# Splitting an expert's weights in place on ScalarE and VectorE, with the token gathers moved

## The diff under test

Each expert's W1 and W3 are loaded into a staging area of their own, and split slice by slice into the tiles in use: in the LAST chunk, as soon as the hidden step of a slice is through, ScalarE writes its high part and VectorE its low part. GpSimd splits only the two pieces of W2, straight into the tile in use, after the last product of the expert before. The second set of weights and the DMA copies are gone. The gathers of token rows are moved: FIRST of the next expert goes out behind the scatters of FIRST, SPARE and LAST behind the scatters of SPARE and LAST of the expert before. In the first part, the one-hot tiles that turn slots into a table of tokens are made by VectorE with three wide operations per batch, where GpSimd made 32 small ones; two of the table's products and its reading come later in the first expert.

```diff
         small_in = sem("small_in")
         ctx_in_sem = sem("ctx_in")
-        stage_in = [sem(f"stage_in{n}") for n in range(NSTAGE)]
+        stage_in = [sem(f"stage_in{n}") for n in range(NPIECE)]
         zeros_set = sem("zeros_set")
...
+        def piece_stage(e, n):
+
+            if e == 0:
+                m = n % UPS
+                return stage_up[:, m % 2 * KD + m // 2, :].rearrange("p (f c) -> p f c", c=P if m == n else D)
+            return stage_down[:, (n - UPS) * KF // 2:(n - UPS + 1) * KF // 2, :]
+
+        def slice_use(f, h):
+            return w13_use[:, f, h, :, :, :].rearrange("p v k c -> p (v k) c")
+
+        def slice_stage(f):
+            return stage_up[:, :, f * P:(f + 1) * P]
+
+        def mark(eng, b):
+
+            def along(x, n):
+                return x.unsqueeze(2).to_broadcast([P, KJ, n])
+
+            lo, by_id = hot_lo[b % 2], hot_id[b % 2]
+            eng.tensor_tensor(lo[:, :, :], iota_h[:, :].unsqueeze(1).to_broadcast([P, KJ, P]),
+                              along(at[:, b, 0, :], P), ALU.is_equal).then_inc(hot_ready, 1)
+            eng.tensor_tensor(by_id[:, :, :], iota_h[:, 0:ET].unsqueeze(1).to_broadcast([P, KJ, ET]),
+                              along(at[:, b, 1, :], ET), ALU.is_equal).then_inc(hot_ready, 1)
+            eng.wait_ge(hot_ready, 3 * b + 2)
+            by_k = by_id[:, :, :].rearrange("p (k j) c -> p k j c", k=TOP_K)
+            eng.tensor_tensor(by_k, by_k,
+                              token_v[:, b, :].unsqueeze(1).unsqueeze(3).to_broadcast([P, TOP_K, J, ET]),
+                              ALU.mult).then_inc(hot_ready, 1)
 
         block = ctx.enter_context(nc.Block())
 
@@ -430,19 +457,22 @@
                 sp.dma_start(xs[:, b * J:(b + 1) * J, :],
                              x[b].rearrange("(p j) d -> p j d", j=J)).then_inc(x_in[b], 16)
 
-            def load_piece(e, n, first=False):
-
-                if not first:
-                    sp.wait_ge(w_ready, NPIECE * e + n - NSTAGE + 1)
-                sp.dma_start(stage[n % NSTAGE][:, :] if n < 4 else
-                             stage[n % NSTAGE][:, :].rearrange("p (k d) -> p k d", d=D),
-                             piece_src(e, n)).then_inc(stage_in[n % NSTAGE], 16)
-
-            for n in range(NSTAGE):
-                load_piece(0, n, first=True)
+            def load_piece(e, n):
+
+                if e and n < UPS:
+                    sp.wait_ge(up_ready, KF * e)
+                elif e:
+                    sp.wait_ge(down_ready, 2 * e)
+                elif n >= UPS:
+                    sp.wait_ge(w_ready, n - UPS + 1)
+                dst = stage_up[:, n % 2 * KD + n // 2, :] if n < UPS else piece_stage(e, n)
+                sp.dma_start(dst, piece_src(e, n)).then_inc(stage_in[n], 16)
+
+            for n in range(3):
+                load_piece(0, n)
             sp.wait_ge(zeros_set, 1)
             sp.dma_start(first_slots.rearrange("(p r) d -> p (r d)", p=P), zeros[:, :]).then_inc(filled, 16)
-            for n in range(NSTAGE, NPIECE):
+            for n in range(3, NPIECE):
                 load_piece(0, n)
 
...
-            def take_up(e):
-
-                sp.wait_ge(w_ready, NPIECE * e + 4)
-                for f in range(KF):
-                    sp.wait_ge(gu_done, STEPS * (e - 1) + KF * LAST + f + 1)
-                    sp.dma_start(w13_use[:, f, :, :, :, :].bitcast(F32).rearrange("p h v k c -> p (h v k c)"),
-                                 w13_next[:, f, :, :, :, :].bitcast(F32).rearrange("p h v k c -> p (h v k c)"))\
-                      .then_inc(w13_in[f], 16)
-
-            def take_down(e):
-
-                sp.wait_ge(w_ready, NPIECE * (e + 1))
-                sp.wait_ge(y_done, YT * e)
-                sp.dma_start(w2_use[:, :, :, :].bitcast(F32).rearrange("p f h d -> p (f h d)"),
-                             w2_next[:, :, :, :].bitcast(F32).rearrange("p f h d -> p (f h d)")).then_inc(w2_in, 16)
 
             keep_x1(0)
             for b in range(1, B):
...
                                  gates[:, b, :, :]).then_inc(gates_set, 16)
+            sp.wait_ge(out_set, 16 * B)
             for e in range(1, E):
                 for n in range(NPIECE):
                     load_piece(e, n)
-                take_up(e)
-                take_down(e)
+
+
+            for n in range(UPS):
+                sp.wait_ge(stage_in[n], 16 * E)
+                sp.sem_inc(stage_in[n], 16)
 
 
...
 
-            def split(e, n, w13, w2):
-
-                wait_alone(pool, stage_in[n % NSTAGE], 16 * (NPIECE // NSTAGE * e + n // NSTAGE + 1), pool_passed)
-                src = piece_stage(n)
-                hi, lo = piece_dst(w13, w2, 0, n), piece_dst(w13, w2, 1, n)
-                pool.tensor_copy(hi, src).then_inc(w_hi, 1)
-                pool.wait_ge(w_hi, NPIECE * e + n + 1)
-                pool.tensor_tensor(lo, src, hi.bitcast(F32), ALU.subtract).then_inc(w_ready, 1)
+            def split(e, n):
+
+                wait_alone(pool, stage_in[n], 16 * (e + 1), pool_passed)
+                hi, lo = piece_dst(0, n), piece_dst(1, n)
+                cast, done = (w_hi, w_ready) if e == 0 else (down_cast, down_ready)
+                pool.tensor_copy(hi, piece_stage(e, n)).then_inc(cast, 1)
+                pool.wait_ge(cast, n + 1 if e == 0 else 2 * (e - 1) + n - UPS + 1)
+                pool.tensor_tensor(lo, piece_stage(e, n), hi.bitcast(F32), ALU.subtract).then_inc(done, 1)
 
             def table_low(b):
 
                 pool.wait_ge(mid_ready, SPLITS * (b + 1))
-                pool.wait_ge(w_ready, NSTAGE)
+                pool.wait_ge(w_ready, 3)
                 pool.wait_ge(table_ready, 2 * b)
                 g = slice((SPLITS - 1) * TAIL, SPLITS * TAIL)
...
                     for b in range(1, B):
                         table_low(b)
 
 
             pool.wait_ge(filled, 16)
-
-            def mark_slots(b):
-                if b >= 2:
-                    pool.wait_ge(tab_done, b - 1)
-                pool.wait_ge(at_ready, b + 1)
-                for i in range(KJ):
-                    pool.tensor_scalar(hot_lo[b % 2][:, i, :], iota_h[:, :], at[:, b, 0, i:i + 1], None,
-                                       ALU.is_equal).then_inc(hot_ready, 1)
-                    pool.tensor_scalar(hot_id[b % 2][:, i, :], iota_h[:, 0:ET], at[:, b, 1, i:i + 1],
-                                       token_v[:, b, i % J:i % J + 1], ALU.is_equal, ALU.mult).then_inc(hot_ready, 1)
 
             def scatter_first(b):
...
-            for b in range(B - 1):
-                mark_slots(b)
+            for b in range(B):
                 scatter_first(b)
-            scatter_first(B - 1)
 
             def column(e, c, t):
...
                     ).then_inc(landed, 16)
-
-            def split_next(e, pieces):
-                if e == E:
-                    return
-                for n in pieces:
-                    if e >= 2 and n == 0:
-                        for f in range(KF):
-                            pool.wait_ge(w13_in[f], 16 * e)
-                    if e >= 2 and n == 4:
-                        pool.wait_ge(w2_in, 16 * e)
-                    split(e, n, w13_next, w2_next)
 
             pool.wait_ge(tokens_set, 16 * B)
...
             for e in range(E):
                 if e:
+                    pool.wait_ge(y_done, YT * e)
+                    split(e, UPS)
+                    split(e, UPS + 1)
                     pool.wait_ge(landed, 16 * YT * e)
                 fetch_partial(e, FIRST)
-                if e:
-                    fetch_tokens(e, SPARE)
-                    fetch_tokens(e, LAST)
-                split_next(e + 1, [0])
                 put_partial(e, FIRST)
+
+                fetch_tokens((e + 1) % E, FIRST)
                 pool.wait_ge(landed, 16 * (YT * e + TILES[FIRST]))
                 fetch_partial(e, SPARE)
                 fetch_partial(e, LAST)
-                split_next(e + 1, [1, 2, 3])
                 put_partial(e, SPARE)
-
-                fetch_tokens((e + 1) % E, FIRST)
-                split_next(e + 1, [4, 5])
+                if e + 1 < E:
+                    fetch_tokens(e + 1, SPARE)
                 put_partial(e, LAST)
+                if e + 1 < E:
+                    fetch_tokens(e + 1, LAST)
             pool.wait_ge(landed, 16 * YT * E)
 
...
                     act.wait_ge(hm_ready, STEPS * e + KF * c + f + 1)
                     act.activation(act_h[:, f, 0:n], hm[f % 2][:, 0:n], ACT.Copy).then_inc(ah_ready, 1)
 
+                def cast_slice(f):
+
+                    if f == 0:
+                        for n in range(UPS):
+                            act.wait_ge(stage_in[n], 16 * (e + 2))
+                    act.wait_ge(gu_done, STEPS * e + KF * LAST + f + 1)
+                    act.activation(slice_use(f, 0), slice_stage(f), ACT.Copy).then_inc(up_cast, 1)
+
                 def hidden(c, n):
                     for f in range(KF):
```

(80 more changed lines are left out.)

## What the kernel has to compute

```python
logits = jnp.clip(xf @ Wr, -CLAMP, CLAMP)
top_v, top_i = jax.lax.top_k(logits, K)
...
pos = jnp.sum(jnp.cumsum(oh.astype(jnp.int32), axis=0) * oh, axis=-1) - 1
kept = pos < cap
pos_safe = jnp.where(kept, pos, cap)
xe = jnp.zeros((E, cap + 1, D), x.dtype).at[experts, pos_safe].set(xf[tokens])[:, :cap]
h = jax.nn.silu(jnp.einsum('ecd,edf->ecf', xe, W1)) * jnp.einsum('ecd,edf->ecf', xe, W3)
ye = jnp.einsum('ecf,efd->ecd', h, W2)
...
out = jnp.zeros((T, D), x.dtype).at[tokens].add(wk[:, None] * yp)
```

## The kernel as it stood

| | before |
|---|---|
| median of 3 launches | 914.11 us (906.51 to 919.64) |
| the profiled execution: its own time, its span | 916.05 us, 914.2 us |
| TensorE matmul busy, share of the span | 732.6 us, 80% |
| VectorE busy | 436.0 us, 48% |
| ScalarE busy | 250.6 us, 27% |
| GpSimd busy | 527.5 us, 58% |
| TensorE busy and granted clock, 563 to 581 us | 17.41 of 18 us, 1.00 |
| the same, 581 to 590 us | 3.67 of 9 us, 0.68 |
| the same, 625 to 650 us | 12.26 of 25 us, 0.66 |

### One profiled run, no edit

How to read it: one execution, slowest core, us unless ns; L and a number is a source line. 1 busy time by engine, 2 the same in 40 slices (tenths; PEclk the granted TensorE clock), 3 DMA queues, 4 the chain that set the end, 5 groups by cost and what they waited for, 6 DMA issues and landing times. The chain is left out here.

```text
span 914.2 us, 11718 instructions
## 1 busy us (share of the span) xinstructions
PE 732.6 (80%) x3810; PEld 633.7 (69%) x3813; DVE 436.0 (48%) x901; ACT 250.6 (27%) x521; POOL 527.5 (58%) x498
## 2 busy tenths in 40 slices
PE   2897965466999889979297999792979997929895
PEld 1457855365889787967296879672978796729774
DVE  7677876252563364434333554343335543533342
ACT  2545541120242222223112222231122322311230
POOL 4423688976853585166816761569166716682461
PEclk9599995587999899989698999896989998969997
DMA  7401340233255224441653254516432545163210
GB/s 271 141 18 43 141 138 3 64 90 104 80 213 195 88 89 173 155 149 46 247 172 100 69 193 155 155 39 247 152 117 70 191 162 149 32 245 110 64 45 22
DMA packets 47626, 112.85 MB, mean 123 GB/s; under 512 B 13693, under 2 KB 26884, under 8 KB 45676
## 3 DMA queue, kind: packets, MB, share of 16 engines
q1 hardware_dynamic: 34396, 84.38, 26.5%
q0 software_dynamic: 13200, 28.10, 11.1%
HBM read 53.13 MB, written 23.59 MB: 84 GB/s over the span
## 5 line engine op out<-in xcount | busy, mean ns | idle before, releaser
L1051 PE MATMUL ps<-w_use,act_h 128*128 128x512 f32 (+1 forms) x536 | 211.5, 430 | 11.7 <-DVE act_l L1390 8.4
L817 ACT ACTIVATE sg<-ps 128x384 f32<-128x384 f32 (+3 forms) x160 | 83.8, 524 | 389.5 <-PE ps L1017 389.5
L1402 DVE TENSOR_TENSOR hm<-sg,ps 128x384 f32<-128x384 f32 (+3 forms) x160 | 95.1, 594 | 200.0 <-ACT sg L817 199.1
L634 POOL DMA_INDIRECT out_dram<-part,put x80 | 81.4, 1017 | 177.8 <-DVE part L1421 152.4
L1053 PE MATMUL ps<-w_use,act_l 128*128 128x256 f32 (+1 forms) x536 | 159.5, 298 | 0.0
L623 POOL DMA_INDIRECT part<-out_dram,put x80 | 85.0, 1062 | 98.8 <-DMA out_dram<-part,put 78.9
L1051 PEld LDWEIGHTS ps<-w_use,act_h 128*128 128x128 f32 (+1 forms) x536 | 110.4, 206 | 40.3 <-issue 9.7
L1390 DVE TENSOR_TENSOR act_l<-hm,act_h 128x384 fp32r<-128x384 f32 (+3 forms) x160 | 133.9, 840 | 1.5
L1015 PE MATMUL ps<-xl_short,w_use 128*128 128x384 f32 (+2 forms) x384 | 128.5, 335 | 4.8 <-issue 3.0
L1016 PE MATMUL ps<-xh_short,w_use 128*128 128x384 f32 (+2 forms) x384 | 127.8, 333 | 0.0
L1017 PE MATMUL ps<-xh_short,w_use 128*128 128x384 f32 (+2 forms) x384 | 127.8, 333 | 0.0
(11 more groups left out here) (209 smaller groups left out, 1004.8 us busy)
## 6 DMA issues: line engine op xcount, KB each, us to landing
w_use<-w_next SPq DMA_DIRECT2D x56, 512.0 KB, 3.2
stage<-in_L_ffn_W_dram SPq DMA_DIRECT2D x48, 512.0 KB, 4.2
w_use<-w_next SPq DMA_DIRECT2D x7, 2048.0 KB, 8.9
xs<-in_x_dram SPq DMA_DIRECT2D x4, 1024.0 KB, 11.8
out_dram<-xs SPq DMA_DIRECT2D x4, 1024.0 KB, 4.0
token_rows<-hn SPq DMA_DIRECT2D x4, 1024.0 KB, 6.9
rows<-token_rows,take POOLq DMA_INDIRECT x83, 3.1
part<-out_dram,put POOLq DMA_INDIRECT x80, 2.8
```

What stands on the lines that cost most here:

```text
L817: act.activation(sg[f % 2][:, 0:n], p_g[f % 2][:, 0:n], ACT.Silu).then_inc(sg_ready, 1)
L1051: pe.matmul(p_y[t % 2][0:m, :], act_h[:, f, ts], w2_use[:, f, :, :].rearrange("p h d -> p (h d)"), start=(f == 0), stop=False)
L1402: dve.tensor_tensor(hm[f % 2][:, 0:n], sg[f % 2][:, 0:n], p_u[f % 2][:, 0:n], ALU.mult)\
```

## Measured

The edit saved 15.3% of the run time.

The changed kernel takes 772.34 us (median; 771.03 to 778.13), the kernel before 913.07 us (median; 906.51 to 919.64). The ratio is 0.847, with a 95% interval of 0.840 to 0.855.

A forecast was written before the change was run, and what follows sets the result against it. TensorE was taken to set the expert loop's pace, except where token rows came late through GpSimd's order of work. 914 - 80 - 15 + 10 = 829 us, stated as 825 us, with 795 to 855 us in 8 of 10 cases.

The forecast's parts named there:

- Waits for token rows: Expert loop: of TensorE's 95.3 us of waits for late rows, 10 us stay and 5 us are added: 80 us off.
- Clock: TensorE in the loop: granted clock of 0.68 and 0.66 around waits recovers, about 1.5 us per wait: another 15 us off.
- Slot marking: First part: marking slots on VectorE costs about what it takes from GpSimd: 0 us.
- VectorE in LAST: LAST chunk: three VectorE operations, 1.8 to 2.5 us, mostly fit a TensorE step of about 2.8 us: 5 us allowed.
- W2's split and the partial sums behind it: After an expert's last product: GpSimd's W2 split (about 8 us) makes FIRST's partial sums nearly late: 5 us more.
- The opposite way out: Loop: waits move to W2's split and partial sums, VectorE bounds LAST by 32 us: about 921 us; slower given 0.02.

## Review

### Why the prediction was right in its direction and wrong in its size

The main cause is that TensorE stopped waiting for token rows. Those waits were 95.3 us in 12 before and are 5.7 us in one after, and the kernel before with nothing changed but the place of the gathers in GpSimd's order took 811.6 us against 911.7 us, with 8.5 us of these waits left: 100 of the 141 us. In that order the gathers had stood behind splits and behind scatters that had yet to land. The order and the work that stood ahead of the gathers overlap, so 100 us is not the worth of the order in every kernel. With the gathers put back to their old places in the changed kernel, where four of the six splits and all copies are gone, the waits were 44.2 us and the time 823.7 us, only 51 us more. With the copies alone left out of the kernel before the time fell to 865.2 us, with most splits alone left out to 868.6 us.

Of the 39 us that remain behind the moved gathers (811.6 to 772.3 us), marking the slots on VectorE, with two of the table's products and its reading made later, brought 22 us when it was made alone (888.4 against 910.9 us). The rest, about 17 us if the parts add up, no run shows alone. The traces point to the splits. With the gathers alone moved TensorE still waited 11.8 us for the low parts of activations that VectorE makes beside GpSimd's splits (1.6 us after), and was busy 9.7 us longer in the loop (596.6 against 586.9 us); with most splits left out of the kernel before, those waits fell from 8.4 to 1.9 us.

The forecast was 914 - 80 - 15 + 10 = 829 us, rounded down to 825 us, in a range of 795 to 855 us. By its terms:

- Waits for token rows, forecast -80 us. The mechanism was right. 10 us were left and 5 us added for the first expert; its wait fell instead from 8.7 to 5.7 us, so the term measured -89.6 us. One time was misread on the way: the 586.6 us given for the end of the seven gathers is that of the sixth, and the seventh ended at 587.8 us, which changes nothing in the argument.
- Clock, forecast -15 us. The mechanism was right, the size half. It was sized as 1.5 us in each of ten waits, by two stretches whose granted clock (0.68 and 0.66) is a mean that takes in idle time. In the kernel before, the clock stood at 0.50 for 3 to 6 us of matmuls behind each of the twelve waits, no longer behind those of 16 us than behind those of 4 us. Half of that time is lost, about 2 us per wait, an estimate. Such stretches also stood behind some waits that the term left out, as behind that of 7.1 us for the slot marking (0.50 from 179 to 184 us). Measured: -28.7 us of busy time in the loop for the same matmuls. With TensorE kept busy by transposes in the eight waits ahead of the SPARE chunk, the time fell by 10 us though no gather was moved. "What's actually happening" in TensorE: Matmul & The Clock Gate, of the Trainium skill, says that the gate's ratio is set by how busy TensorE has been recently; the trace agrees, with a granted clock of 0.50 behind a wait of 4.2 us and of 1.00 behind the same wait with transposes in it.
- Slot marking, forecast 0. This step failed: it took the work to cost VectorE what it cost GpSimd. GpSimd's 32 operations per batch took about 20 us (16 x 641 and 16 x 601 ns), VectorE's three take 5.2 us (2.28 + 1.49 + 1.48 us). The trace of the kernel before had the cheaper engine in it: VectorE marked the fourth batch there, with the same small operations at 335 and 286 ns. Scatters had stood behind GpSimd's marking. The first part became 11.6 us shorter, and TensorE's waits for GpSimd's and VectorE's marking in the first expert (7.1 and 1.1 us) went; one wait of 2.5 us for a hidden product stands in their place.
- VectorE in LAST, the chunk of 512 slots in which it now also makes the low parts of the weights, forecast +5 us. This step failed in its sign. It priced three operations by means of up to 840 ns, taken over all widths and in part while GpSimd's splits ran beside them. Those splits are the work that leaves, and in LAST the subtraction that makes a low part now takes 0.69 us and starts 0.60 us behind the one before. A step has 0.91 us to spare, and TensorE's waits for the low part of the activations fell from 8.4 to 1.6 us.
- W2's split and the partial sums behind it, forecast +5 us. VectorE does wait for partial sums, 16.8 us in 8 waits, but TensorE waits for VectorE there only once, for 0.9 us: the cost is near 0. This step failed too, by a cost that no wait of TensorE shows.

Together the terms missed by about 10 + 14 + 17 + 17 us, near the 57 us between 829 and 772 us. All lie on one side: two doubts were written down as costs, and three gains were priced too low or at nothing. The opposite way out, with waits moved to the W2 split and VectorE bounding LAST (921 us), did not come about: no matmul waited for the W2 split, and VectorE idles 0.91 us in each step of LAST.

### What to carry to other kernels

Before taking work off an engine that issues gathers in order, look at what stands ahead of each gather: moving the gathers alone gave 100 us, with no instruction and no tile added. Parts of a change that shorten the same wait do not add up, so measure such a part both alone and taken out of the whole: 100 us one way and 51 us the other here. When a change takes away idle time of several us on TensorE, add the half-speed work behind each wait, read as the granted clock of the stretch right behind it, and do not price it by the length of the wait. When work moves to another engine, look for rows of the same operation there before its cost is taken to be the same. When a change removes a neighbour that slows an operation, price that operation by the rows without the neighbour.

### What the runs showed of the hardware that had not been expected

GpSimd's splits stretch VectorE's subtractions with two inputs in SBUF (act_l, the low part of the activations), and not the product with one input in PSUM (hm, the hidden activations). VectorE and GpSimd in LAST before (timelines):

```profile
541.08 0.69 DVE L1402 TENSOR_TENSOR hm<-sg,ps 128x512 f32<-128x512 f32 x1 [0.44 <-ACT sg L817]
541.68 2.88 DVE L1390 TENSOR_TENSOR act_l<-hm,act_h 128x512 fp32r<-128x512 f32 x1
...
545.27 0.68 DVE L1390 TENSOR_TENSOR act_l<-hm,act_h 128x512 fp32r<-128x512 f32 x1
```
```profile
541.61 2.40 POOL L559 TENSOR_TENSOR w_next<-stage,w_next 128x1024 fp32r<-128x1024 f32 x1
```

The subtraction took 2.88 us beside a split that started just before it, and 0.68 us at 545.27 us without one. By width, before and after:

```profile
L1390 DVE TENSOR_TENSOR act_l<-hm,act_h 128x512 fp32r<-128x512 f32 x64 | 70.1, 1099 | 0.5
L1390 DVE TENSOR_TENSOR act_l<-hm,act_h 128x384 fp32r<-128x384 f32 x72 | 45.1, 628 | 1.0
```
```profile
L1405 DVE TENSOR_TENSOR act_l<-hm,act_h 128x384 fp32r<-128x384 f32 x72 | 66.0, 917 | 1.1
L1405 DVE TENSOR_TENSOR act_l<-hm,act_h 128x512 fp32r<-128x512 f32 x64 | 43.8, 685 | 0.0
```

The 512 wide form went from 1,099 to 685 ns as the splits left LAST, and the 384 wide form from 628 to 917 ns, as W2's split now runs at the start of FIRST (one took 2.60 us at 496.95 us, beside the split that started at 496.73 us); with most splits left out they took 731 and 555 ns. The product hm kept 688 ns at 512 columns in both. SBUF — State Buffer of the Trainium skill, section "Who interferes with whom", says that a VectorE instruction with two inputs in SBUF contends with a GpSimd instruction that reads SBUF; the trace agrees, with 2.88 against 0.68 us.

The copies of weights within SBUF made scatters into HBM land later: GpSimd waited 78.9 us in all, at the longest 8.8 us, for scatters to land before, and 50.9 us, at the longest 5.2 us, without the copies. No run shows by what means the copies do this.
